# Prologue of a fused attention and feed-forward kernel rebuilt: four K projections ahead of the first V, own tiles normalised on ScalarE, first index and decoded tiles through the sync queue

## What was changed

The prologue of the K and V stage is rewritten. PE runs K of units 0 to 3 (three PSUM banks) and then V of units 0 to 3, with the own tiles' transposes between them in two PSUM banks; ScalarE applies the normalisation of the own tiles and evicts one half of each transposed tile, VectorE the other half. x tiles 1 to 3 are loaded earlier, the second weight block is asked for after the first K projection, and the weights of all blocks stand in GpSimd's queue ahead of its index and decoded tiles; the first ten index tiles and the first eight decoded ones go through the sync queue. `K_MIX` goes from 40 to 54, `PL_PRO` from 6 to 10, and units 0 to 3 get no planes of their own.

```diff
-K_MIX = 40
+K_MIX = 54
...
-        n += 2 if u < 8 else (4 if u % 4 == 0 else 3)
+        if u >= 4:
+            n += 2 if u < 6 else (4 if u % 4 == 0 else 3)
...
-PL_PRO = 6
+PL_PRO = 10
+KS = 8
...
+        def ln_norm_act(scalar, t):
+            x_t, xn = xts[x_slot(t)], xns[xn_slot(t)]
+            scalar.wait_ge(s_rs, t + 1)
+            if t >= 3:
+                scalar.wait_ge(s_t, 2 * (t - 2))
+            for g in range(2):
+                scalar.activation(xn[:, g * 1024 : (g + 1) * 1024],
+                                  x_t[:, g * 1024 : (g + 1) * 1024], AF.Identity,
+                                  bias=nbias[:, t % 2 : t % 2 + 1],
+                                  scale=rstd[:, t % 2 : t % 2 + 1]).then_inc(s_xn, 1)
+
+        def own_evict_a(scalar, t):
+            scalar.wait_ge(s_t, 2 * t + 1)
+            scalar.copy(xT_half(t, 0), ps_t[:]).then_inc(s_xa, 1)
+
+        def own_evict_b(vector, t):
+            vector.wait_ge(s_t, 2 * t + 2)
+            vector.tensor_copy(xT_half(t, 1), ps_u).then_inc(s_xb, 1)
...
             def _(sync):
                 sync.dma_start(out=lut_s[:], in_=lut16).then_inc(s_lut, 16)
                 sync.dma_start(out=xts[0][:], in_=xb[0:128, :]).then_inc(s_x[0], 16)
+                for k in range(2):
+                    dec_idx(sync, k)
...
                 for t in range(1, NT):
-                    if t == 1:
-                        sync.wait_ge(s_wk0[3], 16)
-                    elif t == 2:
-                        sync.wait_ge(s_wv[0], 64)
+                    if t in (2, 3):
+                        sync.wait_ge(s_wk0[2 * t - 4], 16)
...
+                    if t == OT:
+                        for k in range(KS):
+                            dec_idx(sync, k + 2)
+                            dec_out(sync, k)
...
             def _(gpsimd):
...
-                dec_idx(gpsimd, 1)
-                gpsimd.dma_start(out=bk_bf[:], in_=bk).then_inc(s_bk, 16)
+                gpsimd.dma_start(out=bk_bf[:, 0:512], in_=bk[:, 0:512]).then_inc(s_bk0, 16)
                 for c in range(4):
                     gpsimd.dma_start(out=wv_bf[:, 0, 4 * c : 4 * c + 4, :],
-                                     in_=wv[0, :, c * 2048 : (c + 1) * 2048]).then_inc(s_wv[0], 16)
+                                     in_=wv[0, :, c * 2048 : (c + 1) * 2048]).then_inc(s_wv0[c], 16)
+                for j in range(1, 4):
+                    if j == 1:
+                        gpsimd.wait_ge(s_k, 1)
+                    elif j == 3:
+                        gpsimd.wait_ge(s_xn, 2 * OT)
+                    for c in range(4):
+                        gpsimd.dma_start(out=wk_bf[:, j, 4 * c : 4 * c + 4, :],
+                                         in_=wk[j, :, c * 2048 : (c + 1) * 2048]).then_inc(s_wk[j], 16)
+                    if j == 1:
+                        gpsimd.dma_start(out=bk_bf[:, 512:2048], in_=bk[:, 512:2048]).then_inc(s_bk, 16)
+                    elif j == 3:
+                        gpsimd.wait_ge(s_t, 2 * OT)
+                    for c in range(4):
+                        gpsimd.dma_start(out=wv_bf[:, j, 4 * c : 4 * c + 4, :],
+                                         in_=wv[j, :, c * 2048 : (c + 1) * 2048]).then_inc(s_wv[j], 16)
                 kq = tile_at(PL_A[124])
-                for k in range(NK):
+                for k in range(KS, NK):
...
-                    if k < 3:
-                        j = k + 1
-                        gpsimd.wait_ge(s_k, (2, 9, 9)[k])
...
             def _(tensor):
...
+                for t in range(4):
+                    own_pe(tensor, t)
+                    if t == 0:
                         tensor.wait_ge(s_sc8, 1)
...
+                    k_mm(tensor, t)
+                v_mm(tensor, 0)
+                own_pe(tensor, 4)
+                v_mm(tensor, 1)
+                kv_mm(tensor, 0)
+                v_mm(tensor, 2)
+                kv_mm(tensor, 1)
+                own_pe(tensor, 5)
+                v_mm(tensor, 3)
+                kv_mm(tensor, 2)
+                for u in range(4, NU):
+                    k_mm(tensor, u)
```

More of the change, by code:

```diff
@@ L134, in build @@
         mv = sb(es, "mv", [128, 2], F32)
-        rstd = sb(es, "rstd", [128, 1], F32)
+        rstd = sb(es, "rstd", [128, 2], F32)
+        nbias = sb(es, "nbias", [128, 2], F32)
         sdev = sb(es, "sdev", [128, 1], F32)
@@ L218, in build @@
         obank = [pp[1], ps_o]
+        kbank = [pp[0], kvb[2], kvb[3]]
+        ps_u = kvb[4][:].bitcast(BF16).rearrange("p (a b) -> p a b", a=8)
         rbank = [b[:].bitcast(BF16).rearrange("p (a b) -> p a b", a=8) for b in (pp[1], ps_o)]
@@ L225, in build @@
         s_bq = sem("s_bq")
+        s_bk0 = sem("s_bk0")
         s_bk = sem("s_bk")
@@ L234, in build @@
         s_wk0 = [sem(f"s_wk0{i}") for i in range(4)]
+        s_wv0 = [sem(f"s_wv0{i}") for i in range(4)]
         s_wk = [sem(f"s_wk{i}") for i in range(4)]
@@ L241, in build @@
         s_t = sem("s_t")
+        s_rs = sem("s_rs")
+        s_xa = sem("s_xa")
+        s_xb = sem("s_xb")
         s_xe = sem("s_xe")
@@ L247, in build @@
         s_ve = sem("s_ve")
+        s_gis = [sem(f"s_gis{i}") for i in range(2)]
         s_gi = [sem(f"s_gi{i}") for i in range(2)]
+        s_whs = [sem(f"s_whs{i}") for i in range(2)]
         s_e = sem("s_e")
@@ L298, in dec_idx, with wh_done @@
                     eng.wait_ge(s_mn, 7 * (k - 2) + 1)
-            eng.dma_start(out=gi[k % 2][:], in_=gidx[k, :, :]).then_inc(s_gi[k % 2], 16)
+            eng.dma_start(out=gi[k % 2][:], in_=gidx[k, :, :]).then_inc((s_gis if k < KS + 2 else s_gi)[k % 2], 16)
         def dec_out(eng, k):
             eng.wait_ge(s_mn, 7 * (k + 1))
-            eng.dma_start(out=wh[k, :, :], in_=wdec[k % 2][:].bitcast(BF16)).then_inc(s_wh[k % 2], 16)
+            eng.dma_start(out=wh[k, :, :], in_=wdec[k % 2][:].bitcast(BF16)).then_inc((s_whs if k < KS else s_wh)[k % 2], 16)
+        def wh_done(eng, k):
+            if k < KS:
+                eng.wait_ge(s_whs[k % 2], 16 * (k // 2 + 1))
+            else:
+                eng.wait_ge(s_wh[k % 2], 16 * ((k - KS) // 2 + 1))
         act_at = [0, 0]
@@ L313, in dec_act @@
                     if k >= 2:
-                        scalar.wait_ge(s_wh[k % 2], 16 * (k // 2))
+                        wh_done(scalar, k - 2)
                     out = wdec[k % 2]
@@ L329, in dec_code @@
             w32 = gi[k % 2][:].bitcast(I32)
-            vector.wait_ge(s_gi[k % 2], 16 * (k // 2 + 1))
+            if k < KS + 2:
+                vector.wait_ge(s_gis[k % 2], 16 * (k // 2 + 1))
+            else:
+                vector.wait_ge(s_gi[k % 2], 16 * ((k - KS) // 2))
             vector.scalar_tensor_tensor(w32, w32, 4, w32, ALU.logical_shift_left, ALU.bitwise_or)
@@ L340, in dec_pair @@
             if k >= 2:
-                vector.wait_ge(s_wh[k % 2], 16 * (k // 2))
+                wh_done(vector, k - 2)
             vector.tensor_scalar(wdec[k % 2][:], code7[:].bitcast(U8), hi7[:, 0:1], lo7[:, 0:1],
@@ L375, in ln_stats, with ln_scale, own_pe @@
             vector.drain().then_inc(s_var, 1)
+        def ln_scale(vector, t):
+            vector.wait_ge(s_sq, t + 1)
+            if t >= 2:
+                vector.wait_ge(s_xn, 2 * (t - 1))
+            r = rstd[:, t % 2 : t % 2 + 1]
+            vector.reciprocal(r, sdev[:])
+            vector.drain()
+            vector.scalar_tensor_tensor(nbias[:, t % 2 : t % 2 + 1], mv[:, 0:1], -1.0, r,
+                                        ALU.mult, ALU.mult).then_inc(s_rs, 1)
+        def ln_norm_act(scalar, t):
[14 more added lines that the diff above has]
+            vector.tensor_copy(xT_half(t, 1), ps_u).then_inc(s_xb, 1)
+        def own_pe(tensor, t):
+            xn = xns[xn_slot(t)]
+            for g in range(2):
+                tensor.wait_ge(s_xn, 2 * t + g + 1)
+                if t:
+                    tensor.wait_ge(s_xb if g else s_xa, t)
+                for c in range(8):
+                    dc = g * 8 + c
+                    i = tensor.transpose((ps_u if g else ps_t)[:, c, :],
+                                         xn[:, dc * 128 : (dc + 1) * 128], eye_sb[:])
+                i.then_inc(s_t, 1)
         def ln_norm(vector, t):
@@ L379, in ln_norm @@
             vector.wait_ge(s_sq, t + 1)
-            vector.reciprocal(rstd[:], sdev[:])
+            vector.reciprocal(rstd[:, 0:1], sdev[:])
             vector.drain()
[L382 to L385, removed]
+            vector.wait_ge(s_t, 2 * t)
             for g in range(2):
@@ L390, in ln_norm, with xT_evict, xT_pe @@
                                      ALU.subtract, ALU.mult).then_inc(s_xn, 1)
[L392 to L402, removed]
+        def xT_evict(vector, p, g):
+            vector.wait_ge(s_t, 2 * p + g + 1)
+            if p >= OT + 2:
+                vector.wait_ge(s_v, first_unit(p - 1))
+            vector.tensor_copy(xT_half(p, g), ps_t[:]).then_inc(s_xe, 1)
+        def xT_pe(tensor, p, g):
```

(159 more changed lines are left out.)

## The program it belongs to

```python
xn = _layernorm(x)                                  # x: (2, 4096, 2048)
Q = relu(xn @ Wq.T + bq) * decay                    # 16 heads of 128
K = relu(xn @ Wk.T + bk) * decay
V = xn @ Wv.T + bv
KV = einsum('bhnd,bhne->bhde', K, V); Ksum = K.sum(axis=2)
out = einsum('bhnd,bhde->bhne', Q, KV) / (Q . Ksum + 1e-6)
attn = out @ Wo.T + bo
w = lut[idx]                                        # 16-entry table; gate, up, down, 5504 wide
ffn = (silu(xn @ gate.T) * (xn @ up.T)) @ down.T
y = x + attn + ffn
```

## Baseline

| what | value |
|---|---|
| time, median of 3 (lowest to highest) | 2305.32 us (2301.84 to 2305.89) |
| the profiled execution: its time, its span | 2303.71 us, 2302.1 us |
| busy: TensorE, VectorE, ScalarE | 2117.2 us (92%), 1958.8 us (85%), 1968.4 us (86%) |
| granted TensorE clock, cores | 0.973 to 0.977 |
| weights for K and V, GpSimd's queue, issue to landing | 16.8 and 20.7 us (median, 512 KB written each) |

### One profiled run, no edit

The page is one execution under the profiler, slowest core; times in us unless marked ns, Lnnn a source line. Parts: engine busy times, 40 slices in busy tenths (PEclk is TensorE's granted clock), DMA queues, the critical chain, the costliest instruction groups (busy, mean ns, idle before and its releaser), DMA issues.

```text
span 2302.1 us, 31944 instructions; the slowest of 8 cores (2286.1 to 2302.1 us)
## 1 busy us (share of the span) xinstructions
PE 2117.2 (92%) x10561; PEld 985.6 (43%) x10561; DVE 1958.8 (85%) x2304; ACT 1968.4 (86%) x1172; POOL 229.7 (10%) x363
## 2 busy tenths in 40 slices
PE   3759999999998998899899999999999999999995
PEld 1324444444444444444344444444444444444442
DVE  4846888889988999999799899999998888888885
ACT  3448999889988988888789999999999998898995
POOL 1110000000000000000110000000000011303030
PEclk8989999999999999999999999999999999999997
DMA  8763112212222212212742343333333555737522
GB/s 191 159 122 87 54 62 78 79 60 80 87 81 78 79 60 78 81 62 79 141 124 78 119 129 119 124 126 119 130 120 129 156 170 142 222 116 197 169 93 96
DMA packets 70965, 257.73 MB, mean 112 GB/s; under 512 B 9298, under 2 KB 9298, under 8 KB 65554
## 3 DMA queue, kind: packets, MB, share of 16 engines
q0 software_dynamic: 37104, 135.55, 21.7%
q1 hardware_dynamic: 33698, 120.14, 16.0%
HBM read 213.71 MB, written 76.02 MB: 126 GB/s over the span
## 4 chain that ended last, share of the span: by engine, by line
DVEq 36%; PE 19%; DVE 18%; ACT 10%; issue 9%; DMA 7%; POOL 1%; ACTq 0%; POOLq 0%; SPq 0%
DVEq L359 20%; DVE wdec L360 9%; ACT pln L322 9%; PE pp L784 7%; PE pp L797 6%; DVEq L332 5%; DVEq L695 4%; DMA gi<-gidx 4%; DVEq L456 3%; DVE code L338 2%; PE kvb L861 2%; DVE st L372 2%; DMA wv_bf<-wv 2%; DVEq L373 2%; PE pp L861 1%
## 5 line engine op out<-in xcount | busy, mean ns | idle before, releaser
L322 ACT ACTIVATE pln<-gi,bi,sc 128x2048 uint16<-128x2048 int8 x903 | 1832.6, 2086 | 261.1 <-DVE wdec L360 258.7
L360 DVE TENSOR_TENSOR wdec<-wdec,pln 128x2048 uint16<-128x2048 uint16 x903 | 1125.4, 1247 | 118.7 <-ACT pln L322 42.0
L836 PE MATMUL kvb<-xown,wring 128*128 128x512 bf16 x2304 | 508.3, 379 | 0.0
L784 PE MATMUL pp<-wk_bf,xmid 128*128 128x512 bf16 x1536 | 358.2, 387 | 53.1 <-DVE kbuf L698 50.2
L797 PE MATMUL pp<-wv_bf,xmid 128*128 128x512 bf16 x1536 | 347.2, 379 | 2.1 <-ACT vbuf L635 2.1
L836 PEld LDWEIGHTS kvb<-xown,wring 128*128 128x128 bf16 x2304 | 223.3, 98 | 259.3
L784 PEld LDWEIGHTS pp<-wk_bf,xmid 128*128 128x128 bf16 x1536 | 147.0, 99 | 225.5 <-issue 72.9
L861 PE MATMUL kvb<-w3r,hT 128*128 128x512 bf16 x860 | 214.1, 384 | 27.1 <-DMA w3r<-wh 27.1
L797 PEld LDWEIGHTS pp<-wv_bf,xmid 128*128 128x128 bf16 x1536 | 148.0, 98 | 173.6 <-issue 4.8
L299 POOL DMA_DIRECT2D gi<-gidx x129 | 72.0, 558 | 1500.2 <-ACT pln L322 1077.9
L342 DVE TENSOR_SCALAR wdec<-code,hi,lo 128x2048 uint16<-128x2048 uint8 x109 | 148.9, 1366 | 19.5 <-DMA wh<-wdec 3.9
(11 more groups left out here) (100 smaller groups left out, 1438.0 us busy)
## 6 DMA issues: line engine op xcount, KB each, us to landing
wh<-wdec POOLq DMA_DIRECT2D x129, 512.0 KB, 3.2
wring<-wh SPq DMA_DIRECT2D x86, 512.0 KB, 3.4
gi<-gidx POOLq DMA_DIRECT2D x129, 256.0 KB, 3.1
xt<-xb SPq DMA_DIRECT2D x32, 1024.0 KB, 5.2
w3r<-wh SPq DMA_DIRECT2D x43, 512.0 KB, 4.8
wk_bf<-wk POOLq DMA_DIRECT2D x16, 512.0 KB, 16.8
wv_bf<-wv POOLq DMA_DIRECT2D x16, 512.0 KB, 20.7
wq_bf<-wq POOLq DMA_DIRECT2D x16, 512.0 KB, 13.8
```

The costliest lines, as they stand in the source:

```text
L322: scalar.activation(out[:], gi[k % 2][:], AF.Abs, bias=bi8[:, p : p + 1], scale=sc8[:, p : p + 1]).then_inc(s_pl, 1)
L360: vector.tensor_tensor(wdec[k % 2][:], wdec[k % 2][:], pln[(7 * k + m) % NS][:], ALU.min).then_inc(s_mn, 1)
L784: i = tensor.matmul(pp[0][:], xT(t, dc), wk_bf[:, j, dc, :], start=(dc == 0), stop=(dc == DC - 1))
L836: i = tensor.matmul(bank[g % 6][:], wring[k % 3][:, dc * 128 : (dc + 1) * 128], xown[:, dc, h2 * 512 : (h2 + 1) * 512], start=(dc == 0), s ...
```

## Measured

Run time went down by 0.83%.

The changed kernel takes 2284.57 us (median of 20 runs) beside 2305.78 us for the kernel before: ratio 0.9917, 95% interval 0.9892 to 0.9943, so 21 us faster. In some executions of either kernel some cores show a lower granted clock and the time is longer (up to 2621.76 us): the medians of whole times hold these executions, the ratios leave the slow ones out, and the stage times are those of cores that were not slowed, which for one experiment are all that can be given. The profiled execution took 2286.72 us, its span 2285.1 us.

The account below looks back on a forecast made before the run. In the prologue TensorE mostly waits, and weights and tiles must still arrive; in the last stage it waits for ScalarE's planes. Sum: 2305 - 42 - 9 + 19 = 2273, put at 2275 us; range 2260 to 2293 us.

Parts of the forecast that it names:

- The prologue, forecast at 42 us: Start of the K and V stage: the new order removes TensorE's waits of 32.1 and 19.1 us; gain about 42 us.
- The K projection of the 17th unit: Prologue: some 40 MB at about 200 GB/s must arrive first, so it starts near 175 to 180 us, not 220.06.
- the 19.1 us stall behind the weight loads: Prologue: an index tile landed 26.66 us late behind weight loads, stalling VectorE and the K eviction; the new order removes it.
- the wait for the normalised own tiles: Prologue: TensorE's 32.1 us wait was to go, with ScalarE normalising and K projections running while the first V block loads.
- The relief of VectorE: Decode: K_MIX = 54 takes VectorE's part of seven tiles away, 14 us of work; 9 us of gain counted.
- The price in the last stage: Last stage: nine more planes left for ScalarE at 2.09 us each, with small gaps 19 us, in full on the end.
- The rival: Prologue: loads, not order, bound it; gain only 12 us, no eviction relief, tail costs 19: 2312 us; slower given 0.05.

## Review

### Why the prediction was right in direction and range and too large in size

The forecast was 2275 us, a gain of 30 us; measured were 21 us, a ratio of 0.9917 with an interval of 0.9892 to 0.9943. The main cause of the gain is the prologue: the first unit behind the own tiles starts 42.1 us earlier (334.5 to 292.4 us, median of the cores). The main cause of the shortfall is that two later stages grew by 46 us, of which 19 had been forecast; the rest of the K and V stage, which gained 15 us more than forecast, made up for part of it.

**The prologue, forecast at 42 us: measured 42.1.** The number came out by luck. The K projection of the 17th unit was put at 175 to 180 us by the bytes that must arrive, 40 MB at 200 GB/s, and started at 177.09. But 40 MB at 200 GB/s take 200 us; the trace of the changed kernel has 31.59 MB by then, and the K weights of that unit had landed at 106.72 us, and in the last 27 us before it the DMA engines are busy for 0.12 of the time. So the bytes did not set its start. What did was isolated by undoing one part at a time, each measured at the start of the first unit behind the own tiles. With index and decoded tiles put back between the weight loads it starts 18 us later; in the kernel before, that queue change alone gains 15.1 us. (Of the 18 us only 7 are left in the cores' median span at the end.) With the first V projection moved back behind the first K it starts 14.0 us later, TensorE waiting 21.6 us for the V block on the core that was read. With the two planes that the prologue no longer makes put back it starts 8.3 us later: that part is work moved out, not time saved. The three add up to 40.2 of the 42.1 us. What is left, 2 us if parts simply add, is for the earlier x loads, the normalisation on ScalarE and the two banks of an own tile, which were not taken apart. The prediction had the 19.1 us stall behind the weight loads right, as near what the queue is worth. It was wrong that the new order takes the wait for the normalised own tiles (32.1 us on one core) away: as a mean of the cores that wait, with the one for the identity matrix at the start, went from 32.3 to 28.8 us.

**The relief of VectorE, forecast at 9 us: measured 23.8.** With K_MIX back at 40, so that seven tiles fewer have all eight planes made on ScalarE, the stage from unit 32 to the last K projection takes 777.4 us instead of 757.0, so 20.4 us are K_MIX; the kernel before with the queue change alone is 3.0 us shorter there. I had multiplied seven tiles by the 2.1 us of VectorE work removed, 14 us, and cut that by a third. As means of the cores, TensorE's waits in that stage fell from 57.7 to 41.2 us (58.9 with K_MIX at 40), and its matmul work from 721.2 to 714.9 us (717.8). So the wait fell by more than the VectorE work taken out, and the matmuls took less time as well; why a shorter VectorE piece gives more than its own length was not followed further.

**The price in the last stage, forecast at 19 us: measured 29.4.** The mechanism, nine planes more left for ScalarE and TensorE waiting for decoded tiles, was right. Nine planes moved out of it into the gate and up stage took TensorE's wait for decoded tiles from 48.0 back to 27.9 us (26.8 before), and made the stage 14.3 us shorter. What was mis-sized is the price of a plane, put at ScalarE's 2.09 us. K_MIX leaves seven of the nine planes, and with it put back the stage is 19.4 us shorter, 2.8 us a plane; the other two, handed out earlier, took 3.2 us off. Waits for decoded tiles grew by 21 us, and the matmul work itself by 6.4 us as a mean of the cores (416.0 to 422.4 us in that stage), with a granted clock of 0.96 before and 0.94 after; the longest matmuls of that stage are recorded at 634 ns, the usual ones at 379. The forecast had priced the wait alone. One term was missing: in the kernel before, the queue change alone makes the last stage 8.2 us longer with the same planes left, and with the queues put back in the changed kernel it is 5.2 us shorter. Why stays open.

**The missing term: the Q stage, 16.2 us longer.** The prediction said that planes are handed out by unit, 410 instead of 412, and used the two planes only for the last stage. They matter where they end: with two more planes in units 4 and 5, the Q stage takes 125.5 us instead of 141.0 and the kernel 2274.77 us, ratio 0.9855. With 410, the tile that ends at plane 412 is finished behind the first Q eviction, and the store, Q weights and index tiles queued behind it are late; TensorE's waits for Q weights and for VectorE's Q evictions grew from 5.3 and 1.9 to 11.6 and 8.7 us, and went back to 5.8 and 2.2. This was readable before: decoded tiles end with planes 405 and 412, and the tables reached 412 at the last unit and now stop at 410.

So the steps that failed are the terms of the sum after the prologue: relief too small by 15 us, last stage too small by 10, Q stage left out with 16. The errors partly cancelled, so that the total lies closer to the forecast than its terms do. The rival, that loads and not order bound the prologue so that it gives only 12 us, did not come true.

### What to carry to other kernels

When a schedule is counted out by a table, redo the table at every stage border: which tile ends where, and what is queued behind its store. Two planes of 930 were worth 15 us in the Q stage here (and 10 us of the whole time by the medians, 14 by the ratios), as much as the 14 us for the order of K and V. Ask also of a stage that got shorter how much of it was only moved out: 8.3 of the prologue's 42.1 us were two planes. A queue in program order makes a small urgent load as late as the large ones ahead of it, but a new queue only helps when what stands ahead of the load there isn't waiting for the stage that is to be sped up. Work shifted off a busy engine into a stage with slack must be followed to the stage that has none: raising K_MIX won 20.4 us and cost 19.4. And when a forecast of a time comes out, look whether what it was worked out from does too: the start of the 17th unit was met with a sum of bytes that did not hold.

### What the runs showed of the hardware

An index tile of 256 KB asked for on GpSimd's queue behind weight loads landed after 26.66 us, and one on the sync queue, with the DMA engines just as full (share 1.03 in both stretches), after 9.30 us; with the index tiles back on GpSimd's queue in the changed kernel, two of them took 18.1 us each. The Trainium skill, DMA: Bandwidth & Descriptors, SWDGE vs HWDGE vs iDMA, says that the two kinds of queue feed different internal queues of each DMA engine, which it serves in turn; these landings agree. The same page of the Trainium skill, under "Issuing engines are not separate DMA queues", says that issuing from several engines only saves time on the sequencer; for a small load behind large ones these numbers differ, and the measurement decides. The sync queue is no shelter by itself: an x tile of 1 MB asked for on it at 5.99 us, with weight loads on the other queue, took 27.07 us to land, and an index tile asked for there right behind an x tile, at 68.98 us, took 15.6.

The identity matrix, 32 KB, asked for before the index tiles in the old order and after them in the new one, landed after 6.7 us before and 15.7 us after (the pages' DMA issues of the first 210 us). The first K projection started at 19.71 and 21.75 us, so at most 2 us of that reached TensorE's first real work.
